# Three pairs of PSUM banks for the row products, one accumulator bank, and the norm's products beside the turned sums

### What does this kernel compute?

```python
dsc = (h - mu) * jax.lax.rsqrt(var + EPS)
offset = conv2d(dsc, off_w, off_b)
dc = deform_conv(dsc, offset, dc_w, dc_b)     # 9 taps, bilinear samples at shifted positions
nhwc = dc.transpose(0, 2, 3, 1)
m, v = nhwc.mean(-1, keepdims=True), nhwc.var(-1, keepdims=True)
ln = (nhwc - m) * jax.lax.rsqrt(v + EPS) * ln_g + ln_b
return dsc * jax.nn.sigmoid(ln.transpose(0, 3, 1, 2))
```

### What was edited?

Step s of the row products goes to pair s % 3 of the banks 0 to 5 and is issued when DVE is done with step s - 3. The accumulator is bank 6 for both u, so that the first projection of a tile waits for the copy of the tile before. The turned sums move to bank 7, where the norm's products also lie; the centring products come after the steps 8 and 9 of the even tile and wait for the copy of the turned sums, the variance after the steps 2 and 3 of the odd tile, and the turning of the odd tile waits for `y_ready`. ACT and DVE take up their parts of the norm at other steps. The fallback branch is changed alike and isn't shown.

```diff
--- before.py
+++ after.py
@@ -606,7 +606,7 @@
 
                 eng.wait_ge(acc_done, t + 1)
                 copy(A.rearrange("p (r t n) -> p r t n", r=2, t=2)[:, :, u, :],
-                     PS[:, 4 + u, 0:256].rearrange("p (r n) -> p r n", r=2)).then_inc(acc_copied, 1)
+                     PS[:, 6, 0:256].rearrange("p (r n) -> p r n", r=2)).then_inc(acc_copied, 1)
 
             def square(p):
                 eng.wait_ge(cen_done, p + 1)
@@ -654,7 +654,7 @@
                 eng.wait_ge(turned, t + 1)
                 if not first:
                     eng.wait_ge(acc_done, t)
-                copy(Sth, PS[:, 6, 0:GBLK * 128]).then_inc(sth_copied, 1)
+                copy(Sth, PS[:, 7, 0:GBLK * 128]).then_inc(sth_copied, 1)
 
             def mixed_tile(i, u, pair=2, last=False):
 
@@ -663,19 +663,15 @@
                 eng.wait_ge(ys_loaded[u], (i + 1) * 16)
                 for s in range(NS):
                     y_step(t, u, s, first)
-                    if s == 0 and not first:
+                    if s == 3 and not first:
                         copy_turned(t - 1, pair == 0)
-                    if s == 0 and u == 0 and pair == 2:
+                    if s == 4 and u == 0 and pair == 2:
                         gate_log(i - 2)
-                    if s == 1 and u == 1 and pair:
-                        square(i - 1)
-                    if s == 2 and u == 0 and pair == 2:
+                    if s == 6 and u == 0 and pair == 2:
                         gate_value(i - 2)
                     if s == 5 and u == 1 and pair:
-                        log_variance(i - 1)
-                    if s == 6 and u == 1 and pair:
-                        inverse_deviation(i - 1)
-                    if s == 8 and not first:
+                        square(i - 1)
+                    if s == 7 and not first:
                         if u == 1 and pair:
                             eng.wait_ge(cen_done, i)
                         copy_acc(t - 1, 1 - u)
@@ -683,8 +679,12 @@
                         x_distances(t + 1, 1 - u, i + 1 + u)
                     if s == 9 and not last:
                         x_hats(t + 1, 1 - u)
-                    if s == 11 and u == 1 and pair:
-                        gate_exponent(i - 1)
+                    if s == 9 and u == 1 and pair:
+                        log_variance(i - 1)
+                    if s == 10 and u == 1 and pair:
+                        inverse_deviation(i - 1)
+                    if s == 1 and u == 0 and pair == 2:
+                        gate_exponent(i - 2)
 
 
             x_distances(0, 0, 1)
@@ -699,9 +699,10 @@
                         mixed_tile(i, u)
                 mixed_tile(PAIRS - 1, 0)
                 mixed_tile(PAIRS - 1, 1, last=True)
+                copy_turned(T - 1)
+                gate_exponent(PAIRS - 2)
                 gate_log(PAIRS - 2)
                 gate_value(PAIRS - 2)
-                copy_turned(T - 1)
                 copy_acc(T - 1, 1)
                 square(PAIRS - 1)
                 log_variance(PAIRS - 1)
@@ -959,7 +960,7 @@
                 t = i * 2 + u
                 for s in range(NS):
 
-                    v = s % 2
+                    v = s % 3
                     e = hat_of(u, s)
                     eng.wait_ge(e_ready, t * NS + s + 1)
                     eng.wait_ge(rows_done, t * NS + s + 1)
@@ -969,7 +970,7 @@
                         weigh_chunk(t, i, u, s // 4)
                     if s in (3, 6):
                         sum_chunk(t, u, s // 5)
-                    if u == 1 and pair and s == 4:
+                    if u == 1 and pair and s == 7:
                         normed(i - 1)
                     if u == 0 and pair == 2 and s == 8:
                         gate(i - 2)
@@ -1219,7 +1221,7 @@
                     else:
                         j = s % WJ
                         weights, points = win2[half, u, j * 128:(j + 1) * 128], xs_b[half, u, TAPS * 128:XN]
-                    ins = mm(PS[:, 2 * (s % 2) + h, 0:GN], weights, points)
+                    ins = mm(PS[:, 2 * (s % 3) + h, 0:GN], weights, points)
                 ins.then_inc(rows_done, 1)
 
             def project(t, u, s):
@@ -1230,7 +1232,7 @@
                         part = (kx + s) % 2
                         for b in range(DB):
                             at = C * (2 * part + b)
-                            ins = mm(PS[at:at + C, 4 + u, 0:128], dn("dcr", tap * C, (tap + 1) * C),
+                            ins = mm(PS[at:at + C, 6, 0:128], dn("dcr", tap * C, (tap + 1) * C),
                                      hat_of(u, s)[:, b, kx * 128:(kx + 1) * 128], s == 0 and kx < 2, s == NS - WJ - 1 and kx > 0)
                 else:
                     j = s % WJ
@@ -1238,7 +1240,7 @@
                         h, kx = n % 2, n // 2
                         tap = 3 * h + kx
                         at = C * (n % 3)
-                        ins = mm(PS[at:at + C, 4 + u, 128:256], dn("dcr", tap * C, (tap + 1) * C),
+                        ins = mm(PS[at:at + C, 6, 128:256], dn("dcr", tap * C, (tap + 1) * C),
                                  hat_of(u, s)[:, h, kx * 128:(kx + 1) * 128], j == 0 and n < 3, j == WJ - 1 and n in (3, 4))
 
                 ins.then_inc(z_used, 1)
@@ -1248,18 +1250,25 @@
                 if not first:
                     eng.wait_ge(sth_copied, t)
                 for n in range(GBLK):
-                    ins = eng.transpose(PS[:, 6, n * 128:(n + 1) * 128], Smh[:, u, n * 128:(n + 1) * 128], ident)
+                    ins = eng.transpose(PS[:, 7, n * 128:(n + 1) * 128], Smh[:, u, n * 128:(n + 1) * 128], ident)
                 ins.then_inc(turned, 1)
 
             def project_gathered(t, u):
                 eng.wait_ge(sth_copied, t + 1)
-                mm(PS[64:96, 4 + u, 128:256], dn("dcg", 0, C), Sth[:, 0:128], False, True)
+                mm(PS[64:96, 6, 128:256], dn("dcg", 0, C), Sth[:, 0:128], False, True)
                 for n in range(GBLK):
-                    ins = mm(PS[96:128, 4 + u, 128:256], dn("dcg", n * 64 + C, (n + 1) * 64), Sth[:, n * 128:(n + 1) * 128],
+                    ins = mm(PS[96:128, 6, 128:256], dn("dcg", n * 64 + C, (n + 1) * 64), Sth[:, n * 128:(n + 1) * 128],
                              n == 0, n == GBLK - 1)
                 ins.then_inc(acc_done, 1)
 
-            def center(p, first=False):
+            def center(p, copied):
+
+                eng.wait_ge(acc_copied, 2 * p + 2)
+                eng.wait_ge(sth_copied, copied)
+                mm(PS[:, 7, 0:256], k("c1"), A[:, 0:256], True, False)
+                mm(PS[:, 7, 0:256], k("c2"), A[:, 256:512], False, True).then_inc(cen_done, 1)
+
+            def center_all(p, first=False):
                 eng.wait_ge(acc_copied, 2 * p + 2)
                 if not first:
                     eng.wait_ge(y_ready, p)
@@ -1276,25 +1285,27 @@
                 for lo in range(0, NS, BLK):
                     for s in range(lo, lo + BLK):
                         eng.wait_ge(z_ready, t * NS + s + 1)
-                        if s + 2 < NS:
-                            rows(t, u, s + 2, i + 1)
+                        if s + 3 < NS:
+                            rows(t, u, s + 3, i + 1)
                         elif not last:
-                            rows(t + 1, 1 - u, s + 2 - NS, i + 1 + u)
-                    if lo == 0 and pair:
-                        eng.wait_ge(acc_copied, t - 1)
+                            rows(t + 1, 1 - u, s + 3 - NS, i + 1 + u)
+                    if lo == 0 and (pair or u):
+                        eng.wait_ge(acc_copied, t)
                     for s in range(lo, lo + BLK):
                         project(t, u, s)
                     if lo + BLK == 8:
+                        if u == 1 and pair:
+                            eng.wait_ge(y_ready, i)
                         turn_gathered(t, u, pair == 0 and u == 0)
-                        if u == 0 and pair:
-                            center(i - 1, pair == 1)
+                    if lo + BLK == 4 and u == 1 and pair:
+                        variance(i - 1)
+                    if lo + BLK == 10 and u == 0 and pair:
+                        center(i - 1, t + 1)
                 project_gathered(t, u)
-                if u == 0 and pair:
-                    variance(i - 1)
 
             with eng.If(eng.value_load(near_flag[0:1, 0:1], min_val=0, max_val=1) > 0):
-                rows(0, 0, 0, 1)
-                rows(0, 0, 1, 1)
+                for s in range(3):
+                    rows(0, 0, s, 1)
                 for i in (0, 1):
                     for u in range(2):
                         mixed_tile(i, u, i)
@@ -1303,19 +1314,20 @@
                         mixed_tile(i, u)
                 mixed_tile(PAIRS - 1, 0)
                 mixed_tile(PAIRS - 1, 1, last=True)
-                center(PAIRS - 1)
+                center(PAIRS - 1, T)
                 variance(PAIRS - 1)
...
```

(14 more changed lines are left out.)

### What does the profiler show before the change?

The page is one execution under the profiler, slowest core; times in us unless marked ns, Lnnn a source line. Parts: engine busy times, 40 slices in busy tenths (PEclk is TensorE's granted clock), DMA queues, the critical chain, the costliest instruction groups (busy, mean ns, idle before and its releaser), DMA issues.

```text
span 989.1 us, 24497 instructions
## 1 busy us (share of the span) xinstructions
PE 798.1 (81%) x9542; PEld 475.4 (48%) x9542; DVE 722.4 (73%) x998; ACT 571.1 (58%) x757; POOL 406.7 (41%) x452
## 2 busy tenths in 40 slices
PE   3979889225969934898898898898898898898895
PEld 3534458213449922454554554454454454454453
DVE  4687734106937683889889889889889889889885
ACT  3201334002143344778778778778778778778773
POOL 6200001000010035665665665665675675576530
PEclk9998898757989976999999999999999999999999
DMA  5000040241005486577577688577688687678650
GB/s 217 12 0 1 0 86 22 28 87 14 1 1 159 114 241 198 159 211 228 170 204 237 169 210 229 170 204 233 172 207 226 177 204 232 174 200 231 178 151 12
DMA packets 96882, 142.70 MB, mean 144 GB/s; under 512 B 42672, under 2 KB 80912, under 8 KB 92256
## 3 DMA queue, kind: packets, MB, share of 16 engines
q1 hardware_dynamic: 84096, 114.43, 42.2%
q0 software_dynamic: 12448, 25.35, 9.4%
q10 hardware_dynamic: 288, 2.21, 0.6%
HBM read 108.90 MB, written 14.68 MB: 125 GB/s over the span
## 4 chain that ended last, share of the span: by engine, by line
PE 61%; DVE 20%; DMA 6%; issue 5%; SPq 3%; ACT 2%; DVEq 1%; ACTq 0%
PE PS L1027 58%; DVE regW L966 5%; DVE X L763 4%; DVE regH L918 4%; DVE regL L966 3%; PE PS L1251 2%; PE PS L1150 1%; DMA X<-in_x 1%; DVE X L766 1%; DVE stats L767 1%; SPq L341 1%; ACT PAD L516 1%; DMA mix_swap<-regU 1%; DMA regW<-y_swap 1%; DMA u_swap<-regU 1%
## 5 line engine op out<-in xcount | busy, mean ns | idle before, releaser
L465 POOL DMA_INDIRECT regW<-patch_table,regW x384 | 370.6, 965 | 132.5 <-issue 107.3
L1027 PE MATMUL PS<-regL 64*128 64x384 f32 x1152 | 238.9, 521 | 40.8 <-DMA regW<-taps 16.7
L966 DVE SCALAR_TENSOR_TENSOR regW<-regW,PS 128x768 f32<-128x768 f32 x192 | 178.6, 951 | 59.3 <-PE PS L1027 59.0
L966 DVE SCALAR_TENSOR_TENSOR regL<-regL,PS 128x768 f32<-128x768 f32 x192 | 177.2, 951 | 46.7 <-PE PS L1027 45.1
L650 ACT ACTIVATE regL<-regW,spc 128x768 f32<-128x768 f32 x192 | 169.8, 926 | 48.3 <-DMA regW<-positions 32.8
L650 ACT ACTIVATE regW<-regW,spc 128x768 f32<-128x768 f32 x192 | 172.5, 925 | 29.5 <-DMA regW<-positions 20.5
L1027 PEld LDWEIGHTS PS<-regL 64*128 64x128 f32 x1152 | 93.5, 186 | 126.9 <-DVE regW L966 43.1
L1027 PE MATMUL PS<-PAD,taps 128*128 128x512 f32 x224 | 105.1, 628 | 13.3 <-ACT PAD L516 12.6
L1027 PE MATMUL PS<-regL,regW 64*128 64x384 f32 x384 | 79.2, 517 | 43.3 <-DVE regW L966 21.6
L1027 PE MATMUL PS<-regL,spc 128*32 128x128 f32 x2560 | 110.4, 277 | 0.4 <-DVE regL L966 0.4
L1027 PEld LDWEIGHTS PS<-regL,spc 128*32 128x32 f32 x2560 | 80.4, 109 | 52.4 <-issue 51.8
(11 more groups left out here) (120 smaller groups left out, 816.3 us busy)
## 6 DMA issues: line engine op xcount, KB each, us to landing
regW<-positions SPq DMA_DIRECT2D x32, 1536.0 KB, 7.1
regL<-positions SPq DMA_DIRECT2D x64, 288.0 KB
patch_table<-regL SPq DMA_DIRECT2D x35, 256.0 KB, 3.1
regW<-patch_table,regW POOLq DMA_INDIRECT x384
regL<-positions SPq DMA_DIRECT2D x64, 96.0 KB
regW<-taps SPq DMA_DIRECT2D x64, 88.0 KB
regL<-taps SPq DMA_DIRECT2D x32, 160.0 KB
regL<-taps SPq DMA_DIRECT2D x32, 144.0 KB
```

The source lines that it names most:

```text
L465: eng.indirect_dma_start(G[:, u, q * 128:(q + 1) * 128], None, table_d, bass.IndirectOffsetOnAxis(ap=slot[:, u, q:q + 1], axis=0)).then_in ...
L966: eng.scalar_tensor_tensor(out=e, in0=e, scalar=1.0, in1=PS[:, 2 * v:2 * v + 2, 0:GN], op0=ALU.min, op1=ALU.mult).then_inc(z_ready, 1)
L1027: return eng.matmul(out, lhsT, rhs, start=start, stop=stop)
```

### How long did it take before?

| | before |
|---|---|
| median of 3 | 989.45 us (989.06 to 989.61) |
| profiled execution | 990.92 us |
| its span | 989.1 us |
| PE busy | 798.1 us (81%) |
| DVE busy | 722.4 us (73%) |
| ACT busy | 571.1 us (58%) |
| chain that ended last | PE 61%, DVE 20%, DMA 6% |

### What was predicted before the run?

A pair of mixed tiles took 38.3 us with neither PE nor DVE full; its floor is PE's busy 34.05 us. Net 1.9 us a pair times 15.5 pairs is 29 us: 989.45 - 29 = 960 us, range 945 to 977.

### Did it help?

Run time went down by 3.0%.

| | before | after |
|---|---|---|
| median | 989.53 us (989.06 to 990.89) | 960.33 us (959.04 to 961.8) |
| ratio to before | | 0.9703, 95% interval 0.9686 to 0.972 |
| span of the profiled execution | 989.1 us | 958.8 us |
| PE busy | 798.1 us (81%) | 789.6 us (82%) |
| DVE busy | 722.4 us (73%) | 720.8 us (75%) |

The kernel is 29.2 us faster, with the same work on DVE and ACT. The gate's product runs once in a pair of tiles. In the loop its starts lie 483.1 / 13 = 37.16 us apart before and 457.8 / 13 = 35.22 us after, so the mean pair lost 1.94 us.

What follows compares the result with a forecast made beforehand.

Steps and rivals of the forecast that it cites:

- a third pair of PSUM banks lets PE work ahead of DVE: In the 32 mixed tiles, PE runs one step further ahead; about half of DVE's 5.6 us wait goes, 2 to 3 us a pair.
- the net term: Gain of the third pair less the added waits: about 1.9 us of a pair, times 15.5 pairs, 29 us.
- The stall at the shared bank: Centring products wait for ACT's copy of the turned sums, after the next tile's fourth hat: 0.5 to 1 us PE stall a pair.
- The way to a slower kernel: Shared bank and single accumulator tie PE to ACT: each pair loses 3 us, gains 2.5, ending at 997 us; slower 0.09.
- the single accumulator costs little: One accumulator bank for both tiles should cost little: its copy is 0.36 us, behind two row products.

### Why was the prediction right in its total and wrong in its sum?

The forecast was 960 us, faster by 29 us; the kernel took 960.33 us. The agreement in the total is better than the steps deserve.

- **The main cause of the gain, that a third pair of PSUM banks lets PE work ahead of DVE, is shown.** With two pairs put back and all else kept as changed, the kernel took 981.13 us: the third pair is worth 20.8 us of 29.2. PE's waits for DVE between 380 and 940 us are 48.8 us with two pairs and 34.6 us with three. The forecast gave the third pair 2 to 3 us in a pair of tiles (about half of DVE's 5.6 us of waiting), took off 0.5 to 1 us for a new stall, and was left with 1.9 us. Measured with that stall in it, the third pair gave 1.3 us (a mean pair of 36.52 us became one of 35.22), so the net term was 0.6 us too large. Most of this was in the first figure: the two runs without the stall had mean pairs of 34.77 and 34.62 us, so an estimate of the third pair's gain without it is 1.8 to 1.9 us, just under the 2 to 3 us. It stays an estimate, as neither was run with two pairs. The Trainium skill, page "Perfetto Trace Analysis", section "Matmuls", says that independent matmul groups should rotate through PSUM banks so that one is read out while the next is computed. The kernel before did so with two pairs; that a third adds to it the trace shows, with DVE's waits for PE at 87.6 us with two pairs and 71.5 us with three.
- **The stall at the shared bank was foreseen rightly.** The centring products now share a bank with the turned sums; the forecast had them wait for ACT's copy of the sums, behind four hats (bilinear weights) made from late positions, and PE stand 0.5 to 1 us in a pair. PE stood 9.3 us over 15 pairs, 0.6 us each (0.83 us in the pair shown), with a DVE wait of up to 3.7 us behind it. With the copy after the first hat instead of the fourth the kernel took 952.43 us, and with the positions loaded before the windows 949.42 us, so the lateness costs 8 to 11 us by the medians (6 to 10 us by the ratios). The way to a slower kernel, 3 us of new stalls in a pair and 997 us, did not come about: the stalls were a fifth of that. The Trainium skill, page "PSUM — Partial Sum Buffer", section "PSUM bank collisions raise a hardware error", asks for semaphores by bank and quadrant, not by address. Here the columns overlap as well, so the wait is needed by either rule; no run here shows what would come without it.
- **The step that the single accumulator costs little, as its copy takes 0.36 us behind two row products, held in the changed kernel but not for its reason.** It looked at the copy's length and not at what stands before it in ACT's order. Put alone into the kernel before (with the copy one hat earlier), one accumulator took it to 998.55 us, 9.7 us slower: in the odd tile the copy stood behind an Ln that waited 1.97 us for the variance product, and PE waited 1.30 us for it. In the new order of the norm's work no such price shows: 981.13 us with one accumulator and 979.4 us with two, with intervals that overlap.
- **The step that failed is one that was missing: the new places of the norm's work were priced at nothing.** With two pairs of banks, two accumulators and the centring products in their old place, so that only the variance product and ACT's and DVE's order differ from before, the kernel took 975.5 us, 14 us faster than its kernel before. The variance product (0.70 us) used to stand in front of row products that DVE was waiting for, a wait of 0.9 us in each pair, and now runs while DVE multiplies. The mean pair lost 1.0 us (37.16 to 36.16), and that wait is 0.9 us of it. The product's place and ACT's order were not separated by a run, so that the product's place is the cause rests on the trace.
- **The move of the centring products behind steps 8 and 9 was not a gain**: with it and the shared bank the same kernel took 979.4 us, about 4 us more. The forecast gave this move no term of its own beside the stall.

So the steps from 989.5 us are, each as far as it was measured: the order of the norm's work -14, the centring products moved +4, one accumulator +2 (not told from zero), the third pair with its stall -21. The forecast had put -29 us on the third pair with its stall and nothing on the rest. That -21 and the missing -8 add up to the same total is luck.

### What carries over to other kernels?

Where two engines wait for each other in turn and neither is full, one more buffer between them gains, but before counting it look at what an engine does in front of the product that the other one waits for: here a 0.70 us product in front of it stood with a wait of 0.9 us in each pair of 37 us, and the third pair of banks gave 1.3 us. In these traces ACT took up its work in the order of its program, so the price of an instruction is its length plus the waits of what stands ahead of it; a single accumulator, whose 0.37 us copy stood behind a waiting Ln, made the kernel 9.7 us slower. When a bank is given up for depth, follow the release of the shared bank back to its slowest source; here that was a DMA issued last in its queue, and putting it first took the kernel from 960.33 to 949.42 us without a change to any compute engine's program.

### What did the runs show that was not expected?

The positions' transfer itself took a median of 7.1 us before and 7.3 us after from issue to landing; what made it late was its place behind seven window transfers on the same queue (issues from 648.40 to 653.44 us in the changed kernel). In the run with the positions first it was issued at 642.20 us, right behind the x positions (639.53 us): 2.7 us after them, where in the changed kernel it was 7.7 us (645.75 to 653.44 us). The windows then came later, and no wait for them appeared in the loop. PE's one wait for a transfer, 16.4 us at the start of the tiles (until 381 us), is 17.2 us in the changed kernel and 16.7 us in the kernel before.
